# A feed-forward with entmax gates: loops written out, the first three parts rewritten, and three of four rounded gelu outputs written by ScalarE

**Profiler page.** One profiled execution on the slowest core, in us unless ns is written; L12 is line 12 of the kernel. 1 busy time (PEld: TensorE's weight loads), 2 busy tenths in 40 slices (PEclk: granted clock), 3 DMA queues, 4 the chain that ended last, 5 costly groups with the idle time before them and its releaser, 6 DMA issues.

```text
span 1229.0 us, 17256 instructions
## 1 busy us (share of the span) xinstructions
PE 1013.1 (82%) x5218; PEld 776.8 (63%) x5218; DVE 858.3 (70%) x2491; ACT 466.9 (38%) x985; POOL 394.2 (32%) x438
## 2 busy tenths in 40 slices
PE   1538864728869999989999996767999989999995
PEld 1315632514649999957677665447999967667664
DVE  4778948487978988966457524876898876547633
ACT  2214445213424555543334232433554553242330
POOL 2603760501765666510000003645676630000000
PEclk9856986565989999989999997997999989999998
DMA  6000000000000000000000000000000000000002
GB/s 211 0 1 1 0 1 0 0 1 0 1 0 1 1 1 1 1 1 1 1 1 1 1 1 1 0 0 1 1 1 2 1 1 1 1 1 1 1 1 69
DMA packets 6330, 9.50 MB, mean 8 GB/s; under 512 B 624, under 2 KB 4720, under 8 KB 6000
## 3 DMA queue, kind: packets, MB, share of 16 engines
q1 hardware_dynamic: 6256, 8.58, 2.2%
HBM read 6.48 MB, written 2.10 MB: 7 GB/s over the span
## 4 chain that ended last, share of the span: by engine, by line
PE 49%; issue 33%; DVE 9%; POOL 4%; ACT 4%; DVEq 0%; POOLq 0%; DMA 0%; ACTq 0%
PE PS L737 21%; PE PS L830 5%; PE PS L864 5%; PE PS L719 2%; PE PS L574 2%; PE PS L794 2%; PE PS L619 1%; PE PS L647 1%; PE PS L818 1%; PE PS L856 1%; PE PS L595 1%; PE PS L819 1%; PE PS L590 1%; DVE stats L1350 1%; DVE X L1347 1%
## 5 line engine op out<-in xcount | busy, mean ns | idle before, releaser
L1617 DVE SCALAR_TENSOR_TENSOR acc<-PS,gate_s,acc 128x192 f32<-128x192 f32 x512 | 188.1, 406 | 6.7 <-PE PS L737 5.0
L1133 ACT ACTIVATE prod<-PS,gate_s 128x192 f32<-128x192 f32 x384 | 140.2, 418 | 123.6 <-PE PS L737 119.2
L737 PE MATMUL PS<-wqkv_h,xt_h 128*128 128x384 f32 x512 | 181.3, 354 | 1.4 <-ACT prod L1133 1.3
L737 PE MATMUL PS<-wqkv_h,xt_l 128*128 128x384 f32 x512 | 173.4, 339 | 0.0
L737 PE MATMUL PS<-wqkv_l,xt_h 128*128 128x384 f32 x512 | 173.1, 338 | 0.0
L1174 ACT ACTIVATE p_t<-PS 128x512 f32<-128x512 f32 (+3 forms) x160 | 84.0, 532 | 203.0 <-PE PS L821 123.0
L1686 DVE TENSOR_TENSOR mx_s<-PS,att_t 128x512 f32<-128x512 f32 x128 | 87.3, 687 | 97.1 <-PE PS L856 83.6
L864 PEld LDWEIGHTS PS<-late,mx_s 128*128 128x128 f32 x1024 | 134.7, 194 | 26.9 <-issue 20.8
L830 PE MATMUL PS<-p_t,qkv 128*65 128x512 f32 (+3 forms) x320 | 143.3, 533 | 0.0
L864 PE MATMUL PS<-late,mx_s 128*128 128x128 f32 x1024 | 138.3, 279 | 1.2 <-DVE X L1694 1.2
L1653 DVE TENSOR_REDUCE row_max<-PS 128x1 f32<-128x512 f32 (+3 forms) x160 | 94.3, 608 | 47.6 <-PE PS L794 34.0
(11 more groups left out here) (256 smaller groups left out, 1953.2 us busy)
## 6 DMA issues: line engine op xcount, KB each, us to landing
out_dram<-X SPq DMA_DIRECT2D x1, 2048.0 KB, 8.7
raw<-wqkv_dram SPq DMA_DIRECT2D x1, 1536.0 KB, 6.5
late<-late_dram SPq DMA_DIRECT2D x1, 1088.0 KB, 8.6
raw<-split_dram SPq DMA_DIRECT2D x1, 896.0 KB, 9.3
early<-early_dram SPq DMA_DIRECT2D x1, 745.5 KB, 4.5
w_gx<-w_in_dram SPq DMA_DIRECT2D x8, 1.0 KB, 3.9
w_ga<-w_a_dram SPq DMA_DIRECT2D x8, 1.0 KB, 2.4
X<-x_dram SPq DMA_DIRECT2D x2, 0.5 KB, 9.8
```

The source lines that it names most:

```text
L737: last = nc.tensor.matmul(bank(4 + g % RING)[:, 0:2 * QKV], x_part[:, par, tok], w_part[:, cols], start=(m == 0), stop=(m == 2))
L1133: nc.scalar.activation(prod[:, t % 2, 2 * m + h, :], bank(4 + g % RING)[:, h * QKV:(h + 1) * QKV], ACT.Copy, scale=gate_s[:, par, t, e:e + ...
L1617: last = v.scalar_tensor_tensor(acc[:, q, h, :], y, weight, acc[:, q, h, :], ALU.mult, ALU.add)
```

**Starting point.**

| | before |
|---|---|
| median of 3 runs | 1229.52 us (1227.71 to 1229.61) |
| profiled execution: its time, its span | 1230.82 us, 1229.0 us |
| TensorE matmul busy | 1013.1 us (82%) |
| VectorE busy | 858.3 us (70%) |
| ScalarE busy | 466.9 us (38%) |
| GpSimd busy | 394.2 us (32%) |
| chain that ended last | TensorE 49%, issue 33%, VectorE 9%, GpSimd 4%, ScalarE 4% |

**Reference program.**

```python
a = entmax15(layernorm_noaffine(jnp.einsum('btd,de->bte', x, proj)))   # 16 gates a token
g1 = jnp.einsum('bte,er->btr', a, C1)
h = cp_mumoe(x, g1, Win1, Wout1)          # ((x|1) @ Win1) * g1, then @ Wout1.T: 512 wide
h = jax.nn.gelu(h, approximate=False)
g2 = jnp.einsum('bte,er->btr', a, C2)
return cp_mumoe(h, g2, Win2, Wout2)

def entmax15(z):
    z = z / 2.0
    z = z - jnp.max(z, axis=-1, keepdims=True)
    zs = -jnp.sort(-z, axis=-1)
    k = jnp.arange(1, z.shape[-1] + 1, dtype=z.dtype)
    mean = jnp.cumsum(zs, axis=-1) / k
    meansq = jnp.cumsum(zs * zs, axis=-1) / k
    ss = k * (meansq - jnp.square(mean))
    delta = (1.0 - ss) / k
    tau = mean - jnp.sqrt(jnp.clip(delta, 0.0))
    support = jnp.sum((tau <= zs).astype(jnp.int32), axis=-1, keepdims=True)
    tau_star = jnp.take_along_axis(tau, support - 1, axis=-1)
    return jnp.square(jnp.clip(z - tau_star, 0.0))
```

**Patch.** Every loop of an engine becomes a loop of the program that writes the instructions. In the feed-forward's first part VectorE normalises the even chunks and GpSimd the odd ones; ScalarE copies the logits and their negatives to SBUF, and the sort takes the eight largest of each. The entmax works on unscaled logits and multiplies by the inverse variance at its end. GpSimd splits the gates before their transposition, so that one matmul with 128 rows replaces two with 64. In the wide layer ScalarE computes the gelu twice for three of the four blocks, once into the rounded tile.

```diff
-                with pe.Fori(0, CHUNKS // 2 - 1) as i:
+                for i in range(0, CHUNKS // 2 - 1):
...
-        a_s = room_sb("a_s", [P, 2, CT, 4 * E])
-        at_r = room_sb("at_r", [4 * E, 2, CHUNK], F32R)
-        cc_h = room_sb("cc_h", [4 * E, 4 * R], F32R)
-        cc_l = room_sb("cc_l", [4 * E, 4 * R], F32R)
+        a_s = room_sb("a_s", [P, 2, CT, P])
+        at_r = room_sb("at_r", [P, 2, CHUNK], F32R)
+        cc = room_sb("cc", [P, 4 * R], F32R)
...
-                normalise(s)
+                pool.wait_ge(sem("norm_ready", s), REP[s] + 1)
+                for c in range(1, CHUNKS, 2):
...
+                    nc.gpsimd.tensor_tensor(xn[:, 1], xn[:, 1], rstd[:, CT * c:CT * c + CT].unsqueeze(2).broadcast_to([P, CT, D]),
+                                            ALU.mult).then_inc(sem("xn_odd", s), 1)
...
-                        for at in (0, 2 * E):
-                            last = nc.gpsimd.tensor_copy(a_s[:, par, :, at:at + E], gate[:, bass.ds(CT * c, CT), :])
-                        last.then_inc(sem("a_ready", s), 1)
+                        here = gate[:, CT * c:CT * c + CT, :].unsqueeze(2).broadcast_to([P, CT, 2, E])
+                        parts = a_s[:, par, :, 0:4 * E].rearrange("p t (w m e) -> p t w m e", w=2, m=2)
+                        own.did(nc.gpsimd.tensor_copy(parts[:, :, :, 0, :].bitcast(F32R), here))
+                        own.settle()
+                        nc.gpsimd.tensor_tensor(parts[:, :, :, 1, :], here, parts[:, :, :, 0, :], ALU.subtract).then_inc(sem("a_ready", s), 1)
...
                     for layer in (1, 0):
-                        for m, part in enumerate((cc_h, cc_l)):
-                            last = nc.tensor.matmul(bank(2 + 2 * layer + par)[:, :], part[:, 2 * R * layer:2 * R * (layer + 1)], at_r[:, par, :],
-                                                    start=(m == 0), stop=(m == 1))
+                        last = nc.tensor.matmul(bank(2 + 2 * layer + par)[:, :], cc[:, 2 * R * layer:2 * R * (layer + 1)], at_r[:, par, :],
+                                                start=True, stop=True)
...
+                    nc.scalar.activation(lg[:, CT * c:CT * c + CT, :], logits, ACT.Copy)
+                    nc.scalar.activation(e1[:, CT * c:CT * c + CT, :], logits, ACT.Copy, scale=-1.0).then_inc(sem("lg_copied", s), 1)
...
-                act.wait_ge(sem("lv_ready", s), REP[s] + 1)
-                nc.scalar.activation(st_a[:, :], st_a[:, :], ACT.Sqrt).then_inc(sem("ls_ready", s), 1)
+                act.wait_ge(sem("lg_moved", s), REP[s] + 1)
+                nc.scalar.activation(e4[:, :, :], lg[:, :, :], ACT.Square).then_inc(sem("lg_squared", s), 1)
+                act.wait_ge(sem("srt_moved", s), REP[s] + 1)
+                nc.scalar.activation(e3[:, :, :], srt[:, :, :], ACT.Square).then_inc(sem("srt_squared", s), 1)
...
                         nc.scalar.activation(h_s[:, j, :], bank(j)[:, :], ACT.Gelu).then_inc(sem("gelu_done", s), 1)
+                        if j > 0:
+                            nc.scalar.activation(h_h[:, j, :], bank(j)[:, :], ACT.Gelu).then_inc(sem("h_hi", s), 1)
...
+                def sort(c):
+                    dve.wait_ge(sem("lg_copied", s), after(C0 + c))
+                    carry_wait(dve)
+                    for n in range(CT * c, CT * c + CT):
+                        own.did(v.max(srt[:, n, 0:8], lg[:, n, :]))
+                        own.did(v.max(e2[:, n, 0:8], e1[:, n, :]))
+
+                normal(0)
+                for c in range(CHUNKS):
+                    if c % 2 == 0 and c + 2 < CHUNKS:
+                        normal(c + 2)
+                    sort(c)
...
                 if s == 0:
                     split_weights()
...
-                    for t in range(CT):
-                        own.did(v.max(srt_s[:, par, t, 0:8], bank(2 + par)[:, t * E:(t + 1) * E]))
...
-                        last = v.match_replace(rest_s[:, t, :], srt_s[:, par, t, 0:8], bank(2 + par)[:, t * E:(t + 1) * E], -3e38)
...
-                    for t in range(CT):
-                        own.did(v.max(srt_s[:, par, t, 8:16], rest_s[:, t, :]))
...
+                own.did(v.tensor_tensor(srt[:, :, 0:8], srt[:, :, 0:8], top.unsqueeze(2).broadcast_to([P, TILES, 8]), ALU.subtract))
+                v.scalar_tensor_tensor(srt[:, :, 8:16], e2[:, :, 7::-1], -1.0, top.unsqueeze(2).broadcast_to([P, TILES, 8]),
+                                       ALU.mult, ALU.subtract).then_inc(sem("srt_moved", s), 1)
...
-                    v.tensor_tensor(at_r[2 * E:4 * E, par, :], bank(par)[2 * E:4 * E, :], at_r[2 * E:4 * E, par, :].bitcast(F32),
-                                    ALU.subtract).then_inc(sem("at_lo", s), 1)
...
-                    dve.wait_ge(sem("gelu_done", s), OC * c + (OC * C0 + j + 1))
-                    v.tensor_copy(h_h[:, j, :], h_s[:, j, :]).then_inc(sem("h_hi", s), 1)
+                    if j == 0:
+                        dve.wait_ge(sem("gelu_done", s), OC * (C0 + c) + 1)
+                        v.tensor_copy(h_h[:, 0, :], h_s[:, 0, :]).then_inc(sem("h_hi_first", s), 1)
...
-                        if behind and j == 0:
+                        if behind and j == 1:
                             add(c - 1, 1 - par)
```

More of the change, by code:

```diff
@@ L418, in normalise @@
                 pool.wait_ge(sem("norm_ready", s), REP[s] + 1)
-                with pool.Fori(0, CHUNKS // 2) as i:
+                for i in range(0, CHUNKS // 2):
                     for par in range(2):
@@ L440, in ffn @@
                         pool.wait_ge(sem("at_done", s), free(C0 + c))
-                        for at in (0, 2 * E):
-                            last = nc.gpsimd.tensor_copy(a_s[:, par, :, at:at + E], gate[:, bass.ds(CT * c, CT), :])
-                        last.then_inc(sem("a_ready", s), 1)
-                with pool.Fori(0, CHUNKS) as c:
+                        here = gate[:, CT * c:CT * c + CT, :].unsqueeze(2).broadcast_to([P, CT, 2, E])
+                        parts = a_s[:, par, :, 0:4 * E].rearrange("p t (w m e) -> p t w m e", w=2, m=2)
+                        own.did(nc.gpsimd.tensor_copy(parts[:, :, :, 0, :].bitcast(F32R), here))
+                        own.settle()
+                        nc.gpsimd.tensor_tensor(parts[:, :, :, 1, :], here, parts[:, :, :, 0, :], ALU.subtract).then_inc(sem("a_ready", s), 1)
+                for c in range(0, CHUNKS):
                     for j in range(OC - 1):
-                        pool.wait_ge(sem("h_hi", s), OC * c + (OC * C0 + j + 1))
+                        if j == 0:
+                            pool.wait_ge(sem("h_hi_first", s), C0 + c + 1)
+                        else:
+                            pool.wait_ge(sem("h_hi", s), (OC - 1) * (C0 + c) + j)
                         nc.gpsimd.tensor_tensor(h_l[:, j, :], h_s[:, j, :], h_h[:, j, :].bitcast(F32), ALU.subtract).then_inc(sem("h_lo", s), 1)
@@ L526, in heads @@
                 second_value(0, 0)
-                with pool.Fori(0, ROW_TILES // 2 - 2) as i:
+                for i in range(0, ROW_TILES // 2 - 2):
                     for n in (1, 2):
@@ L558, in chunk_loop @@
                 ahead(0, 0)
-                with pe.Fori(0, pairs - 1) as i:
+                for i in range(0, pairs - 1):
                     for par in range(2):
@@ L596, in project, with to_xt @@
                                      start=True, stop=True).then_inc(sem("u_done", s), 1)
[L598 removed]
+                def to_xt(c, par):
+                    pe.wait_ge(sem(("xn_even", "xn_odd")[c % 2], s), C0 // 2 + c // 2 + 1)
+                    pe.wait_ge(sem("xt_copied", s), free(C0 + c))
+                    for t in range(CT):
+                        last = nc.tensor.transpose(bank(par)[:, t * P:(t + 1) * P], xn[:, par, t, :], ident[:, :])
+                    last.then_inc(sem("xt_done", s), 1)
+                chunk_loop(CHUNKS // 2, to_xt, project)
                 def turn_weights(c, par):
                     pe.wait_ge(sem("a_ready", s), after(C0 + c))
[L604 removed]
+                    pe.wait_ge(sem("at_copied", s), free(C0 + c))
                     carry_wait(pe)
                     for t in range(CT):
[L607 removed]
+                        last = nc.tensor.transpose(bank(par)[:, t * P:(t + 1) * P], a_s[:, par, t, :], ident[:, :])
                     last.then_inc(sem("at_done", s), 1)
@@ L612, in rank_gates @@
                         ahead(c + 1, 1 - par)
-                    pe.wait_ge(sem("at_lo", s), after(C0 + c))
+                    pe.wait_ge(sem("at_copied", s), after(C0 + c))
                     pe.wait_ge(sem("z1_done", s), free(C0 + c))
@@ L696, in recurrence @@
                 ahead(0, 0)
-                with pe.Fori(0, per_row // 2) as i:
+                for i in range(0, per_row // 2):
                     for par in range(2):
@@ L934, in heads @@
                 attended(0, 0)
-                with pe.Fori(0, ROW_TILES // 2 - 2) as i:
+                for i in range(0, ROW_TILES // 2 - 2):
```

(98 more changed lines are left out.)

62 lines of the change are left out of this document (9 added, 53 removed).

**Outcome.** New time over old: 0.9552, so faster.

The changed kernel takes 1174.01 us (median of 4 runs, 1171.16 to 1176.77) against 1229.39 us: a ratio of 0.9552, 95% interval 0.9522 to 0.9582, or 55.4 us less.

What follows compares the result with a forecast made beforehand. Bounds taken: VectorE then TensorE in the first part, TensorE in the third, VectorE in the wide layer; entmax leaves TensorE idle. -7-18-14-10-3+6 = -46 us gives 1183 us, range 1166 to 1203; faster 0.95.

Steps and rivals of the forecast that it cites:

- Entmax: Feed-forward stretch with TensorE idle: 26 full-width passes become about 19, some half width, one root round trip less; -9 us, twice.
- Third part: Feed-forward gate matmuls, TensorE busy 14.72 of 16 us: two of four go, chunk about 3 us to 2; -7 us, twice.
- Wide layer: Feed-forward part with VectorE full: three casts of 0.51 us per chunk move to ScalarE, TensorE next; -5 us, twice.
- Written-out loops: Engine loops written out save registers and branches; -3 us.
- Clock at the start of the wide layer: Wide layer begins sooner after TensorE's idle time, first chunks may run at clock 0.50; +6 us for both passes.
- The strongest way to the other side: Whole wide layer at clock 0.50: its 48 us become about 74, twice, giving 1236 us; no chance of its own.
- First part: Feed-forward sort with fewer steps: 9 us less in the first pass, 4 given back, 2 less in the second; -7.
- The weight splits behind the sort: First pass of the feed-forward: weight splits, now behind the sorts, give back 4 of the 9 us gained.

**Why the prediction was nearly right, and where it was not.**

The main cause is as forecast: both feed-forward passes lose serial work on the engine that paces each of their parts. The two profiles lie 59.6 us apart, a little more than the medians, and the two passes hold 53.9 of that. In the second pass the entmax stretch went from 27.3 to 18.3 us, the third part from 24.9 to 15.5, the wide layer from 43.9 to 36.8; that is 25.5 of the 28.0 us that this pass lost, and the first pass lost 25.9 us in the same places. About a quarter of the whole gain, 13.9 of 55.4 us, comes with the written-out loops alone, for which the forecast had 3. The forecast of -46 us came to -55.4; that it came so near is in part luck, since terms that were too small (loops, third part, wide layer) met others that were too large (entmax, clock).

Entmax, forecast -9 us twice: its stretch lost 9.0 us twice, but the agreement is luck. The stretch begins at the last first-projection matmul (252.13 us before, 222.17 after). Before, the sort of the last chunk reached 3.5 us into it, now 0.3; the first instruction of the second pass's entmax, before and after:

```profile
255.66 0.69 DVE L1388 TENSOR_REDUCE mean<-lg 128x32 f32<-128x512 f32 x1 [0.21 <-DVE srt L1379]
...
222.47 0.19 DVE L1416 COPY st_b<-srt 128x32 f32<-128x32 f32 x1
```

From there to the end of its last VectorE instruction the entmax takes 22.7 us in 34 instructions before, and 16.8 us in 26 after: -5.9 us. The instructions of more than 0.6 us went from 26 to 19, as forecast, and a full-width one costs 692 ns before and after; 7 x 0.69 is 4.8 us, so the 9 us of the forecast were too many. The other 3.2 us are the sort's, which the forecast had counted in the first part. Some 2 us of what this stretch lost come with the written-out loops alone (25.3 us in the kernel before with its loops written out).

Third part, forecast -7 us twice because two of four matmuls go: measured -9.3 twice, and the reason given was half of it. In the changed kernel the chain of this part stays on VectorE after the first chunk, three instructions every 1.91 us (the first of two chunks):

```profile
80.00 0.70 DVE tx_s L1457
...
81.91 0.70 DVE tx_s L1457
```

With the matmuls issued twice again, over 128 rows, the changed kernel needs only 1.3 to 1.7 us more a pass; with the subtraction of the gates' rest part put back on VectorE it needs 5.3 us more, and the kernel takes 1182.6 us. The forecast read the engine that was full, TensorE at clock 0.50, and did not count the one right behind it: VectorE needed 2.8 us a chunk there against TensorE's 3.0. That the change relieves both is what made a chunk 1.9 us. For TensorE either half of the change is nearly enough by itself: with half the matmuls over 64 rows, at clock 0.50, the part takes 17.3 us, and with all of them over 128 rows 17.2 and 16.8, against 15.6 and 15.5 with both. Four over 64 rows were not run in the changed kernel. With the subtraction still on VectorE, the one matmul over 128 rows gave 24.3 (loops written out) - 20.8 = 3.5 us.

Wide layer, forecast -5 us twice because three casts of 0.51 us leave VectorE: measured -7 twice, of which 1.5 are the loops'. With the casts put back, and with them the old place of the addition of the chunk before, the kernel took 1186.1 us, 12.1 us more, and the chain of its wide layer stays on VectorE at 5.62 us a chunk. Without them TensorE paces it at 4.76 us.

Written-out loops, forecast -3 us, with no row behind it: this is the term that was most mis-sized. The kernel before with nothing but its loops written out takes 1216.9 us, 13.9 us less. The gain is spread: 2.0 us in the second pass's entmax stretch, most of it the end of the sort, 0.5 us in each third part, 1.5 us in each wide layer, 1.2 us in the recurrence, 2.2 us in the small attention. 3.1 us came in the expert stages, which hold no loop, and that is not explained. In the wide layer VectorE was busy 45.26 of 48 us, and yet there was 1.5 us a pass to be had. In the whole profile "issue" on the chain that ended last falls from 33% to 26% by the loops alone.

Clock at the start of the wide layer, forecast +6 us for both: the stretch from the last gate matmul to the first output grew by 0.3 and 0.7 us. The first chunk does run at 0.50, but it did so before as well (from 108 to 111 us there, from 90 to 96 us now). Granted clock of the changed kernel, first pass, from windows of TensorE alone:

```profile
72.00:74.00 2.00, 2.00 (x9) 0.50 0.00 0
74.00:76.00 2.00, 1.94 (x10) 0.70 0.00 0
76.00:78.00 2.00, 1.14 (x6) 1.00 0.00 0
...
90.00:92.00 2.00, 2.00 (x6) 0.50 0.00 0
...
96.00:98.00 2.00, 2.00 (x10) 1.00 0.00 0
```

It rises 4 us after the third part begins, falls at that part's end, where TensorE was busy 1.73 of 6 us, and is back at 1.00 before the second chunk. The strongest way to the other side, a whole wide layer at 0.50, did not come.

First part, forecast -7 us for both passes: -1.0 and -3.3 us in the two profiles compared, besides the 3.2 us a pass of the sort that lie in the entmax stretch. This cannot be told from chance: with the same code there, this stretch of the first pass took 27.3 to 35.2 us in five profiles, that of the changed kernel and of four experiments that keep its first part.

The weight splits behind the sort were to give back 4 us. They do hold up the first pass's entmax, by 4.9 us (48.06 to 52.96 us), but the kernel before lost as much at this place in another way, so that the first pass's entmax stretch is 4.8 us longer than the second's before (32.1 - 27.3) and after (23.1 - 18.3). Each time a short instruction of VectorE stands beside one long instruction of GpSimd, here before and then after (timeline):

```profile
45.33 6.66 POOL L432 TENSOR_TENSOR wqkv_l<-raw,wqkv_h 128x3072 fp32r<-128x3072 f32 x1
47.74 4.30 DVE L1379 COPY srt<-srt_s 128x64 f32 x1
...
44.15 6.67 POOL L436 TENSOR_TENSOR wqkv_l<-raw,wqkv_h 128x3072 fp32r<-128x3072 f32 x1
48.06 3.04 DVE L1338 CAST wo_h<-raw 128x512 fp32r<-128x512 f32 x1
```

The same copy takes 0.20 us in other chunks, and the same cast 0.41 us in the run with the gates' rest part put back on VectorE, where it starts after GpSimd's instruction; there the splits take 2.3 us and not 4.9. Here they end 0.05 and 0.28 us after GpSimd's.

One step was left out of the sum: VectorE's normalisation of the even chunks. In the changed kernel it meets GpSimd's of the odd ones (timeline), and in the run with the rest part put back it does not:

```profile
32.55 2.69 DVE L1387 TENSOR_SCALAR xn<-X,mean,rstd 128x128 f32<-128x128 f32 x4
...
32.87 1.16 POOL L425 TENSOR_TENSOR xn<-X,mean 128x512 f32<-128x512 f32 x1 [4.67 <-PE PS L612]
...
35.29 0.66 PE L612 MATMUL PS<-early,xn 128*128 128x128 f32 x4 [0.74 <-DVE xn L1387]
```

```profile
32.92 1.10 DVE L1385 TENSOR_SCALAR xn<-X,mean,rstd 128x128 f32<-128x128 f32 x4
```

The same four instructions take 1.10 us alone and 2.69 us beside GpSimd's, and TensorE waits for them. The Trainium skill, in "SBUF — State Buffer", section "Who interferes with whom", says that VectorE's copy, cast and tensor_scalar can take the pair of SBUF ports that it shares with GpSimd, and that whichever comes second then waits for the whole instruction. By that rule the trace agrees: such a tensor_scalar is 328 ns at its shortest and 2085 at its longest in the changed kernel, and the copy and the cast above end just after GpSimd's instruction.

**What to carry to other kernels.**

When one engine is full, look for the engine right behind it and count what the change takes from that one too: here 3.0 us a chunk stood before 2.8; with the first alone relieved a chunk took 2.6 (20.8 / 8), with both 1.9. Loops of an engine with short bodies cost time on the pacing engine itself even where it looks 94% busy, so test them by themselves before pricing them. Before pricing a stretch, look which instructions lie in it: 3.5 us of the entmax stretch were the sort's. And before trusting a few microseconds of one profile, compare the same code's stretch in several.

**What was not expected of the hardware.**

Zeros moved the granted clock. In the kernel before, TensorE was busy for 23.89 of the 24.8 us of the third part, its gate matmuls over 64 rows, and the clock stayed at 0.50 (1.2 GHz) to the end of it; with those rows padded to 128 by zeros it rose to 1.00 (2.4 GHz) within about 8 us. In the changed kernel it rises after 4 us, and with only the gate matmuls cut to 64 rows it stays at 0.50 for 17.20 us in which TensorE is busy 17.20. The Trainium skill, in "TensorE: Matmul & The Clock Gate", section "What's actually happening", lets the clock follow how busy TensorE has been recently. By that rule alone, with busy as the trace counts it, the 64-row stretches should have been granted the full clock too, and the padding would have changed no time; the measurement says otherwise. The gain is small in this kernel, 1.7 us a pass, since VectorE is close behind.

The first part of a pass varies from profile to profile with the moment at which TensorE's rate changes. The same code, once in the changed kernel and once in the run with the rest part put back, had a granted clock of 1.00 from 30 to 48.60 us in the one and 0.82 from 30 to 55.55 us in the other:

```profile
30.00:55.55 25.55, 23.92 (x92) 16.59 (x90) 10.23 (x69) 10.09 (x27) 14.53 (x7) 0.82 0.00 1
```

Both hold the same 92 matmuls, for 15.50 and 23.92 us of TensorE's time. The clock in this view does not show all of it. In the second run it reads 1.00 up to 46 us, yet the same two first-projection matmuls took 2.06 us and then 1.10 us:

```profile
35.88 2.06 PE L602 MATMUL PS<-xt,early 128*128 128x512 f32 x2
...
39.85 1.10 PE L602 MATMUL PS<-xt,early 128*128 128x512 f32 x2
```

At 50.09 us, where the view gives 0.50, they take 2.06 us again. So the matmuls ran at the lower rate up to almost 40 us, and the 1.00 that the view gives for the start of an execution is not to be trusted; in the kernel before these pairs take 2.05 us at 30.02 and 1.10 us at 33.56 us, so that the 1.00 which the view gives there from 13 to 50 us holds from about 33 us on. In the five profiles of this code the first fast pair starts at 31.1 us (casts put back), 31.3 (changed kernel), 39.9 (matmuls twice, and rest part put back) and 44.2 us (64 rows), and in the two of 39.9 us the rate fell once more at about 46 us. Their first parts took 27.3, 27.5, 32.2, 35.2 and 30.9 us. In the one of 44.2 us TensorE was busy 10.00 of 10 us from 30 to 40 us at the lower rate; what sets the moment no run here shows. The four timed runs of the changed kernel stand in two pairs, at 1171 and 1176 us; that this is why was not tested.
